# The gate's SiLU made per pair of tiles from a tanh and a VectorE product, in a fused Mamba and gated feed-forward block

## The chip, the cores and the metric

One core of a Trainium2 chip runs the whole program. The metric is the time of one execution on the device, in microseconds (us); less is better. Five engines take part: TensorE (PE in the profile) multiplies matrices and writes to PSUM, VectorE (DVE) and ScalarE (ACT) read and write both SBUF and PSUM, GpSimd (POOL) works in SBUF, and SyncE (SP) issues the transfers. Each engine works through its own instructions in order and waits on semaphores that the others count up.

## What is computed

The input is `x`, 4 sequences of 1024 tokens with 512 values each, in float32. Two blocks follow each other, each between two layer norms and with a residual:

```python
x = x + layernorm(mamba(layernorm(x)))
x = x + layernorm(ffn(layernorm(x)))

# mamba, with 1024 inner channels and 16 states per channel
hidden, gate = split(x @ W_in + b_in)
c     = silu(causal_depthwise_conv(hidden, 4 taps) + b_conv)
dt, B, C = split(c @ W_x);  delta = softplus(dt @ W_dt + b_dt)
h[t]  = exp(delta[t] * A) * h[t-1] + delta[t] * c[t] * B[t]
y[t]  = sum_n h[t] * C[t] + c[t] * d
out   = (y * silu(gate)) @ W_out + b_out

# ffn, with Hadamard transforms that the kernel folds into its weights first
out   = (silu(x @ Wg) * (x @ Wu)) @ Wd
```

The layer norms have no scale and no shift; their epsilon is 1e-5.

## The kernel before

`hadamard_block` folds the Hadamard transforms into the feed-forward weights and writes those to HBM. `fused_block` then does everything else and takes most of the time. It cuts the 4096 tokens into 16 chunks of 256 tokens, and the work of a chunk into 32 slots. The loop `run` goes over chunks `c` and slots `k`, on every engine separately; in each slot an engine's function `slot` issues what a table of slots names. Five chunks are in flight: `cur` (c) is scanned, `front` (c+1) is projected and convolved, `back` (c-1) is gated and projected out, `ff` (c-2) runs the feed-forward part, `fold` (c-3) finishes it. So the order of the work is written out by hand for each engine, and semaphores tie the engines together.

Two slots make one state `n` of the scan. In each slot ScalarE makes decays (`exps`, L831, exponentials written to PSUM), VectorE runs two scans (L1000) with other work between them, TensorE transposes the result into the PSUM tile `hT` (`turn_h`, L575), and VectorE adds it to an accumulator (`add_h`, L1008 and L1011). TensorE fills the rest of a slot with the input projection (`in_proj`, L588), the output projection (`out_proj`, L629 and L631), the x projection (L597, L603), and the feed-forward matmuls (`up_gate`, L645; `down`, L658).

The PSUM tile `pM`, 2 x 256 values per partition, is single: all projections of the Mamba block pass through it one after the other, in the order `M_SEQ`. TensorE counts `m_filled` when a use is written, and waits for `m_evac` (`begin_m`) before it writes the next one.

The gate of a chunk passes through `pM` in four pairs of tiles. TensorE writes pair 0 in slots 16 and 17, pair 1 in 18 and 19, pair 2 in 28 and 29, pair 3 in 30 and 31 (`PE_GATE`). ScalarE's `gates` (L840) adds the bias and copies the pair to the SBUF tile `gate`; it stands in slots 18, 20 and 30 (`ACT_GATE`) and, for pair 3, in slot 0 of the next chunk. In slot 3 of that chunk `gate_silu` (L845) makes the SiLU of the whole gate in place, 2048 values per partition; the exponentials need a table load before and after it. In slot 6 GpSimd's `gating` (L1177) multiplies it into y, and from slot 8 TensorE multiplies the product by `w_out`.

What follows these places in the order of their engines: on TensorE the next use of `pM` is pair 1 in slot 18 after pair 0, the x projection in slot 20 after pair 1, pair 3 in slot 30 after pair 2, and after pair 3 the first hidden pair of `front` in slot 0 (`PE_HID`), behind which `turn_f` (L557) stands in slot 1. On ScalarE `conv_silu` (L787) comes right behind `gates` in slot 18, and the first LayerNorm of the output (L746) behind it in slot 20. On VectorE the last work of each slot is `add_h`; slot 1 begins with a scan, then `f_low` (L1025) and `silu_up` (L1033, L1035).

The feed-forward part already makes its SiLU without a SiLU pass: `tanh` (L861) of half the gate, and then (tanh + 1) times the gate on VectorE (L1033). Its factor of a half is folded into a scale.

Of the kernel before, what the change touches and what calls it, by code (L numbers as in the profile page):

```python
# [6 lines left out]
ALU = mybir.AluOpType  # L7
# [215 lines left out]
def fused_block(nc, x, W, scratch_bc, scratch_ug, scratch_wd, out):  # L223
    ctx = ExitStack()
    with ctx:
# [24 lines left out]
        half_gate = sb("half_gate", [P, 2 * HT])  # L250

# [50 lines left out]
        tap_done = sem("tap_done"); tap_added = sem("tap_added"); conv_done = sem("conv_done"); gate_done = sem("gate_done")  # L302
# [216 lines left out]
        def _(pe):  # L519
# [100 lines left out]
            def out_proj(j, steps):  # L620
                for i in steps:
                    tb, dt = divmod(i, DT + 1)
                    if dt == 0:
                        begin_m(("out", j, tb))
                    if i == 0:
                        pe.wait_ge(y_gated, j + 1)
                    o = pM[:, :, :].rearrange("p a t -> p (a t)")
                    if dt < DT:
                        pe.matmul(o, gate[:, dt, tb * P:(tb + 1) * P], w_out[:, dt, :], start=(dt == 0), stop=False)  # L629
                    else:  # L630
                        pe.matmul(o, ones[:, :], b_out[:, :], start=False, stop=True).then_inc(m_filled, 1)  # L631
# [105 lines left out]
        def _(act):  # L737
# [96 lines left out]
            def gates(j, pair):  # L834
                if pair == 0 and j:
                    act.wait_ge(o_evac, TB * j)
                full(("gate", j, pair))
                for a in range(2):
                    dt = 2 * pair + a
                    e = act.activation(gate[:, dt, :], pM[:, a, :], ACT.Identity, bias=b_in[:, DT + dt:DT + dt + 1])  # L840
                e.then_inc(m_evac, 1)

            def gate_silu(j):
                act.wait_ge(m_evac, M_NO["gate", j, 3] + 1)
                act.activation(gate[:, :, :], gate[:, :, :], ACT.Silu).then_inc(gate_done, 1)  # L845
# [31 lines left out]
            def slot(c, k, cur, front, back, ff, fold):  # L877
# [24 lines left out]
                if k == 3 and back is not None:  # L902
                    gate_silu(back)
# [31 lines left out]
            def front0():  # L935
                act.wait_ge(loaded, 16 * NLOAD)
                act.activation(a_neg[:, :, :], a_neg[:, :, :], ACT.Exp).then_inc(setup_a, 1)
                normalise("x", xb, xb, 0, xn_done)
                xT(0)
                for pair in range(4):  # L940
                    hidden(0, pair)
                    for dt in (2 * pair, 2 * pair + 1):
                        conv_taps(0, dt)
                conv_silu(0)
                x_proj(0)
                turn_bc(0)
                for pair in range(4):
                    dt_proj(0, pair)
                softplus(0)
                normalise("x", xb, xb, 1, xn_done)  # L950
                act.wait_ge(setup_d, 2)
                first_decay(0)
# [4 lines left out]
        def _(dve):  # L957
# [78 lines left out]

            def slot(c, k, cur, front, back, ff, fold):
# [26 lines left out]
                elif n == 0 and back is not None:  # L1064
                    add_h(back, NST - 1, tb)

            def front0():
# [5 lines left out]
                dve.tensor_scalar(half_gate[:, :], half_gate[:, :], 0.5, None, ALU.mult).then_inc(setup_d, 1)  # L1073
                dve.wait_ge(setup_a, 1)
                dve.tensor_scalar(a_neg[:, :, :], a_neg[:, :, :], -1.0, None, ALU.mult).then_inc(setup_d, 1)
                x_stats(1)
# [4 lines left out]
        def _(pool):  # L1081
            def moments(w, j):
                wait_first(pool, mv_done[w], TB * (j + 1), pool_passed)
                pool.tensor_scalar(veps[w][:, :], mv[w][:, :, 1], EPS, 1.0, ALU.add, ALU.mult).then_inc(veps_done[w], 1)
# [78 lines left out]
            def decay0(c):  # L1163
# [4 lines left out]
                else:  # L1168
                    pool.wait_ge(setup_d, 2)
# [4 lines left out]
            def gating(j):  # L1174
                pool.wait_ge(y_skip, DT * (j + 1))
                pool.wait_ge(gate_done, j + 1)
# [139 lines left out]
```

## Time and profile before

| | before |
|---|---|
| time, median of 3 runs | 3085.69 us (3083.27 to 3087.45) |
| time of the profiled execution | 3081.18 us |
| its span, first to last instruction | 3079.3 us |
| TensorE, matmuls | 2651.4 us, 86% |
| VectorE | 2278.0 us, 74% |
| GpSimd | 2084.9 us, 68% |
| ScalarE | 1840.9 us, 60% |
| mean granted TensorE clock | 0.952 |

A share is the busy time over the span. Matmuls are pipelined and their ends are modelled, so a busy TensorE is not one at its peak. The share is a mean over stages with different limits: what a change in one stage is worth is read from the waits in that stage. Idle time of an engine off the chain costs nothing.

### The profile page before, as it was taken

The page shows a single profiled execution, that of the slowest core. Times are in us where ns is not written, and L with a number is a line of the kernel's source. Part 1 is how long each engine was busy: PE and PEld are TensorE (multiplying, and loading weights), DVE is VectorE, ACT ScalarE, POOL GpSimd, SP SyncE. Part 2 cuts the span into 40 slices and gives each one's busy share as a digit, 9 for nine tenths or more (in the row PEclk, how much of TensorE's full clock was granted, in tenths as well). Part 3 has the DMA queues.
Part 4 walks back from the last instruction along what each step waited for, and adds up shares of the span by engine and source line. Part 5 has one row for each costly group of instructions (what it writes and reads, how often), then busy time and mean ns, then how long its engine had stood idle before and what let it go on. Part 6 is the DMA issues. An engine that isn't in the chain of part 4 may idle for free.

```text
span 3079.3 us, 46415 instructions
## 1 busy us (share of the span) xinstructions
PE 2651.4 (86%) x16064; PEld 2235.2 (73%) x16064; DVE 2278.0 (74%) x2552; ACT 1840.9 (60%) x3968; POOL 2084.9 (68%) x1716
## 2 busy tenths in 40 slices
PE   2456777999898999999898989999998989988987
PEld 1145656787878788787878788787878787877776
DVE  7808898787787878788777878787877878788321
ACT  1247676667576766567675766666675767654221
POOL 5238797768686877768586867767686868776221
PEclk8767899999999999999999999999999999999999
DMA  5731114555555556555555555565565555545586
GB/s 223 270 117 59 49 54 157 184 188 205 185 188 193 204 187 207 175 207 201 180 196 190 197 198 197 185 209 191 189 206 185 188 194 197 199 168 206 194 295 232
DMA packets 163741, 573.60 MB, mean 186 GB/s; under 512 B 17458, under 2 KB 19891, under 8 KB 129716
## 3 DMA queue, kind: packets, MB, share of 16 engines
q1 hardware_dynamic: 163508, 570.64, 53.5%
q8 instruction: 129, 2.11, 0.3%
q14 instruction: 104, 0.85, 0.1%
HBM read 536.49 MB, written 34.08 MB: 185 GB/s over the span
## 4 chain that ended last, share of the span: by engine, by line
PE 58%; DVE 13%; ACT 13%; issue 5%; DMA 2%; POOL 1%; DVEq 0%; POOLq 0%; ACTq 0%; SPq 0%
PE pF L645 21%; PE hT L575 10%; PE pM L588 8%; PE pD L658 7%; PE pM L629 5%; DVE acc L1011 5%; DVE h L1000 4%; ACT decay L831 3%; PE pM L603 1%; PE pM L597 1%; DMA wug<-scratch_ug 1%; ACT tap L782 1%; DVE prod L1033 1%; ACT L831 1%; PE hT L567 1%
## 5 line engine op out<-in xcount | busy, mean ns | idle before, releaser
L1000 DVE TENSOR_TENSOR_SCAN h<-decay,dbx 128x512 f32<-128x512 f32 x1024 | 1215.4, 1209 | 367.1 <-ACT decay L831 305.3
L1130 POOL TENSOR_TENSOR dbx<-u,bb 128x2048 f32<-128x2048 f32 (+1 forms) x272 | 1177.1, 4328 | 131.7 <-DVE h L1000 129.7
L831 ACT ACTIVATE decay<-delta,a_neg 128x255 f32<-128x255 f32 x2048 | 874.8, 467 | 394.7 <-DVE h L1000 386.8
L645 PE MATMUL pF<-fxT_hi,wug 128*128 128x256 f32 x4096 | 830.5, 295 | 14.9 <-DMA wug<-scratch_ug 8.6
L575 PE MATMUL hT<-ident,h 128*128 128x128 f32 x4096 | 566.5, 284 | 219.2 <-DVE acc L1011 199.9
L575 PEld LDWEIGHTS hT<-ident,h 128*128 128x128 f32 x4096 | 488.1, 146 | 340.5 <-issue 261.7
L645 PEld LDWEIGHTS pF<-fxT_hi,wug 128*128 128x128 f32 x4096 | 683.7, 199 | 25.1 <-DMA wug<-scratch_ug 13.9
L1011 DVE SCALAR_TENSOR_TENSOR acc<-hT,bcT,acc 128x1024 f32<-128x1024 f32 x480 | 606.3, 1263 | 53.8 <-PE hT L575 53.5
L645 PE MATMUL pF<-fxT_lo,wug 128*128 128x256 f32 x2048 | 593.7, 290 | 0.0
L588 PE MATMUL pM<-xnT,w_in 128*128 128x256 f32 x2048 | 492.9, 385 | 8.1 <-ACT hid L769 3.4
L588 PEld LDWEIGHTS pM<-xnT,w_in 128*128 128x128 f32 x2048 | 376.5, 193 | 53.5 <-ACT hid L769 5.4
L645 PEld LDWEIGHTS pF<-fxT_lo,wug 128*128 128x128 f32 x2048 | 409.2, 200 | 0.3
L658 PE MATMUL pD<-wd,prod_hi 128*128 128x512 f32 x1024 | 359.4, 432 | 5.9 <-DMA wd<-scratch_wd 4.4
L1193 POOL TENSOR_TENSOR prod_lo<-prod,prod_hi 128x256 fp32r<-128x256 f32 x256 | 187.3, 732 | 174.8 <-ACT prod_hi L868 174.2
L1186 POOL TENSOR_TENSOR conv<-conv,tap 128x256 f32<-128x256 f32 x384 | 277.4, 728 | 34.4 <-ACT tap L782 14.2
L1116 POOL COPY carry<-h 128x8 f32<-128x8 f32 x192 | 37.0, 193 | 388.3 <-issue 211.4
L1033 DVE SCALAR_TENSOR_TENSOR prod<-th,pF 128x256 f32<-128x256 f32 x256 | 107.5, 420 | 250.9 <-ACT th L861 246.9
L861 ACT ACTIVATE th<-pF,half_gate 128x256 f32<-128x256 f32 x256 | 119.3, 466 | 278.0 <-PE pF L645 277.9
L868 ACT ACTIVATE prod_hi<-prod 128x256 fp32r<-128x256 f32 x256 | 105.2, 411 | 238.1 <-PE pD L658 212.3
L629 PE MATMUL pM<-w_out,gate 128*128 128x512 f32 x512 | 241.2, 594 | 0.0
L658 PEld LDWEIGHTS pD<-wd,prod_hi 128*128 128x128 f32 x1024 | 183.9, 190 | 72.0 <-issue 38.9
L658 PE MATMUL pD<-wd,prod_lo 128*128 128x512 f32 x512 | 202.3, 395 | 0.0
(108 smaller groups left out, 2519.3 us busy)
## 6 DMA issues: line engine op xcount, KB each, us to landing
wug<-scratch_ug SPq DMA_DIRECT2D x256, 1024.0 KB, 4.8
wd<-scratch_wd SPq DMA_DIRECT2D x256, 512.0 KB, 4.2
w_in<-in_W_in SPq DMA_DIRECT2D x256, 256.0 KB, 2.9
bb<-scratch_bc SPq DMA_DIRECT2D x128, 256.0 KB, 4.9
scratch_ug<-split_hi SPq DMA_DIRECT2D x8, 1024.0 KB, 6.2
scratch_ug<-split_lo SPq DMA_DIRECT2D x8, 1024.0 KB, 6.8
xb<-in_hidden_states SPq DMA_DIRECT2D x16, 512.0 KB, 5.0
xr<-in_hidden_states SPq DMA_DIRECT2D x16, 512.0 KB, 5.5
```

What stands on the lines that cost most here:

```text
L575: mm = pe.transpose(hT[:, dt * P:(dt + 1) * P], h[n % 2][:, dt, tb * P:(tb + 1) * P], ident[:, :])
L588: mm = pe.matmul(pM[:, a, :], w[:, kt, :], xnT[j % 2][:, kt, :], start=(kt == 0), stop=(kt == KT - 1))
L629: pe.matmul(o, gate[:, dt, tb * P:(tb + 1) * P], w_out[:, dt, :], start=(dt == 0), stop=False)
L645: mm = pe.matmul(pF[:, which, :], wug[no % 2][:, 2 * which + a, kt, :], fxT[b][:, kt, :], start=(kt == 0 and i == 0), stop=(kt == KT - 1 a ...
L658: mm = pe.matmul(pD[tb][:, :], split[a][:, tb * P:(tb + 1) * P], wd[no % 2][:, b, :], start=(ft == 0 and i == 0), stop=(ft == HT - 1 and i ...
L831: e = act.activation(da[q % 2][:, i, 1:], delta[c % 2][:, dt, 1:], ACT.Exp, scale=a_neg[:, dt, n:n + 1])
L1000: dve.tensor_tensor_scan(row(h[n % 2][:, tiles, :]), row(da[q % 2][:, :, :]), row(dbx[n % 2][:, tiles, :]), 0.0, ALU.mult, ALU.add).then_i ...
L1011: dve.scalar_tensor_tensor(acc[c % 2][:, tb, :], hT[:, :], cn, acc[c % 2][:, tb, :], ALU.mult, ALU.add).then_inc(acc_done, 1)
L1033: dve.scalar_tensor_tensor(prod[no % 2][:, :], th[:, :], 1.0, pF[:, 1, :], ALU.add, ALU.mult).then_inc(silu_done, 1)
L1130: pool.tensor_tensor(dbx[n % 2][:, tiles, :], u[:, tiles, :], rows, ALU.mult).then_inc(done if restarts(c) else prod_done, 1)
L1186: pool.tensor_tensor(conv[j % 2][:, dt, :], conv[j % 2][:, dt, :], tap[dt % 2][:, k, :], ALU.add).then_inc(tap_added, 1)
L1193: pool.tensor_tensor(prod_lo[no % 2][:, :], prod[no % 2][:, :], prod_hi[no % 2][:, :].bitcast(F32), ALU.subtract).then_inc(p_lo, 1)
```

## The change

The whole-gate SiLU in slot 3 goes away. Instead `gates` issues, behind the two copies with bias of a pair, two tanh of half the biased value, from `pM` back into `pM`. VectorE then makes (tanh + 1) times the copied pair in one instruction of 128x512, `gate_up`, at the end of slots 18, 20 and 30, and of slot 0 for pair 3. That is twice the SiLU. `m_evac` of a gate pair is now counted by this product on VectorE, no longer by the copy on ScalarE. The factor of two is left in: the output bias is doubled, and the LayerNorm behind it takes four times the epsilon. Two constants are made at the start on VectorE, and it waits there for the output weights' load before it doubles the bias; TensorE waits for that bias at its first use.

```diff
@@ pe: out_proj
+                        if j == 0:
+                            pe.wait_ge(setup_d, 4)
                         pe.matmul(o, ones[:, :], b_out[:, :], start=False, stop=True).then_inc(m_filled, 1)
@@ act: gates
                 for a in range(2):
                     dt = 2 * pair + a
-                    e = act.activation(gate[:, dt, :], pM[:, a, :], ACT.Identity, bias=b_in[:, DT + dt:DT + dt + 1])
-                e.then_inc(m_evac, 1)
-
-            def gate_silu(j):
-                act.wait_ge(m_evac, M_NO["gate", j, 3] + 1)
-                act.activation(gate[:, :, :], gate[:, :, :], ACT.Silu).then_inc(gate_done, 1)
+                    act.activation(gate[:, dt, :], pM[:, a, :], ACT.Identity, bias=b_in[:, DT + dt:DT + dt + 1])
+                for a in range(2):
+                    dt = 2 * pair + a
+                    e = act.activation(pM[:, a, :], pM[:, a, :], ACT.Tanh, scale=0.5, bias=half_b[:, DT + dt:DT + dt + 1])
+                e.then_inc(gate_tanh, 1)
@@ act: slot
-                if k == 3 and back is not None:
-                    gate_silu(back)
@@ dve
+            def gate_up(j, pair):
+                dve.wait_ge(gate_tanh, DT // 2 * j + pair + 1)
+                two = lambda t: t.rearrange("p a t -> p (a t)")
+                g = two(gate[:, 2 * pair:2 * pair + 2, :])
+                dve.scalar_tensor_tensor(g, two(pM[:, :, :]), 1.0, g, ALU.add, ALU.mult).then_inc(m_evac, 1)
@@ dve: slot
                     add_h(back, NST - 1, tb)
+                if k == 0 and back is not None:
+                    gate_up(back, 3)
+                if cur is not None and k in ACT_GATE:
+                    gate_up(cur, ACT_GATE[k])
@@ dve: front0
                 dve.tensor_scalar(half_gate[:, :], half_gate[:, :], 0.5, None, ALU.mult).then_inc(setup_d, 1)
+                dve.tensor_scalar(half_b[:, :], b_in[:, :], 0.5, None, ALU.mult).then_inc(setup_d, 1)
                 dve.wait_ge(setup_a, 1)
                 dve.tensor_scalar(a_neg[:, :, :], a_neg[:, :, :], -1.0, None, ALU.mult).then_inc(setup_d, 1)
+                dve.wait_ge(loaded_late, 16 * (NLATE + 1))
+                dve.tensor_scalar(b_out[:, :], b_out[:, :], 2.0, None, ALU.mult).then_inc(setup_d, 1)
                 x_stats(1)
@@ pool: moments
-                pool.tensor_scalar(veps[w][:, :], mv[w][:, :, 1], EPS, 1.0, ALU.add, ALU.mult).then_inc(veps_done[w], 1)
+                pool.tensor_scalar(veps[w][:, :], mv[w][:, :, 1], 4 * EPS if w == "o" else EPS, 1.0, ALU.add, ALU.mult).then_inc(veps_done[w], 1)
@@ pool: gating
                 pool.wait_ge(y_skip, DT * (j + 1))
-                pool.wait_ge(gate_done, j + 1)
+                pool.wait_ge(m_evac, M_NO["gate", j, 3] + 1)
                 pool.tensor_tensor(gate[:, :, :], conv[j % 2][:, :, :], gate[:, :, :], ALU.mult).then_inc(y_gated, 1)
```

## Rows read from the trace of the kernel before

**Rows 1.** The page: busy time by engine, and the chain's shares by engine.
```profile
PE 2651.4 (86%) x16064; PEld 2235.2 (73%) x16064; DVE 2278.0 (74%) x2552; ACT 1840.9 (60%) x3968; POOL 2084.9 (68%) x1716
...
PE 58%; DVE 13%; ACT 13%; issue 5%; DMA 2%; POOL 1%; DVEq 0%; POOLq 0%; ACTq 0%; SPq 0%
```

**Rows 2.** Groups on ScalarE: line, out<-in, shapes, count | busy us, mean ns | idle before.
```profile
L861 ACT ACTIVATE th<-pF,half_gate 128x256 f32<-128x256 f32 x256 | 119.3, 466 | 278.0 <-PE pF L645 277.9
...
L840 ACT ACTIVATE gate<-pM,b_in 128x256 f32<-128x256 f32 x128 | 52.4, 459 | 5.3 <-PE pM L588 5.3
...
L845 ACT ACTIVATE gate<-gate 128x2048 f32<-128x2048 f32 x16 | 30.6, 1912 | 0.2
```

**Rows 3.** Timeline of ScalarE, slots 3 and 4: start us, us, instruction.
```profile
1018.62 1.28 ACT L845 ACT_TABLE_LOAD   x1
...
1021.85 1.28 ACT L831 ACT_TABLE_LOAD   x1
1023.14 0.87 ACT L831 ACTIVATE decay<-delta,a_neg 128x255 f32<-128x255 f32 x2
```

**Rows 4.** Timeline of VectorE, slot 4; brackets at a line's end would show a wait.
```profile
1025.39 2.33 DVE L1000 TENSOR_TENSOR_SCAN h<-decay,dbx 128x512 f32<-128x512 f32 x2
```

**Rows 5.** Timeline of ScalarE, slot 0.
```profile
1003.89 0.81 ACT L840 ACTIVATE gate<-pM,b_in 128x256 f32<-128x256 f32 x2
```

**Rows 6.** Groups on VectorE: products that take one operand from PSUM.
```profile
L1033 DVE SCALAR_TENSOR_TENSOR prod<-th,pF 128x256 f32<-128x256 f32 x256 | 107.5, 420 | 250.9 <-ACT th L861 246.9
...
L159 DVE SCALAR_TENSOR_TENSOR split_lo<-had_ps,su_ug,split_hi 128x512 fp32r<-128x512 f32 x32 | 23.2, 746 | 6.7 <-ACT split_hi L216 5.3
```

**Rows 7.** Timeline of VectorE: slots 31, 0, 1, 19 and 20.
```profile
995.29 0.42 DVE L1033 SCALAR_TENSOR_TENSOR prod<-th,pF 128x256 f32<-128x256 f32 x1 [1.64 <-ACT th L861]
...
1005.54 1.26 DVE L1011 SCALAR_TENSOR_TENSOR acc<-hT,bcT,acc 128x1024 f32<-128x1024 f32 x1
...
1008.89 1.29 DVE L1025 TENSOR_TENSOR fxT_lo<-hT,fxT_hi 128x512 fp32r<-128x512 f32 x2 [0.95 <-ACT fxT_hi L760]
...
1102.81 1.22 DVE L1000 TENSOR_TENSOR_SCAN h<-decay,dbx 128x512 f32<-128x512 f32 x1 [3.68 <-ACT decay L831]
...
1109.35 1.26 DVE L1011 SCALAR_TENSOR_TENSOR acc<-hT,bcT,acc 128x1024 f32<-128x1024 f32 x1
```

**Rows 8.** The chain that ended last, in order of time: slots 30, 0 and 18.
```profile
989.10 0.14 issue
...
991.18 3.56 PE pF L645 x24
...
1003.61 2.88 PE pF L645 x24
...
1096.54 0.82 ACT gate L840 x2
1097.38 1.28 ACT L787
```

**Rows 9.** Timelines of TensorE and VectorE, slot 0 of chunk 1.
```profile
357.11 3.72 PE L588 MATMUL pM<-xnT,w_in 128*128 128x256 f32 x16 [1.15 <-ACT gate L840]
...
357.89 1.26 DVE L1011 SCALAR_TENSOR_TENSOR acc<-hT,bcT,acc 128x1024 f32<-128x1024 f32 x1
```

**Rows 10.** Timeline of TensorE, slots 30, 20 and 24; brackets: idle us before, and releaser.
```profile
989.24 1.94 PE L575 MATMUL hT<-ident,h 128*128 128x128 f32 x8 [2.21 <-DVE acc L1011]
...
1107.33 1.06 PE L575 MATMUL hT<-ident,h 128*128 128x128 f32 x8 [1.74 <-DVE acc L1011]
...
1111.10 1.03 PE L597 MATMUL pM<-conv,w_x 128*128 128x256 f32 x4
...
1129.66 1.94 PE L575 MATMUL hT<-ident,h 128*128 128x128 f32 x8 [2.89 <-DVE acc L1011]
```

**Rows 11.** Timeline of GpSimd at the end of the set-up.
```profile
223.37 0.63 POOL L1170 TENSOR_TENSOR da<-a_neg,delta 128x128 f32<-128x128 f32 x1 [25.78 <-ACT delta L813]
```

**Rows 12.** A stretch: busy of PE, PEld, DVE, ACT, POOL; granted clock; DMA share; GB/s.
```profile
989.30:992.70 3.40, 3.40 (x17) 3.40 (x18) 3.40 (x4) 2.34 (x6) 1.44 (x1) 0.51 0.57 198
```

More of the change, by code:

```diff
@@ L250, in fused_block @@
         half_gate = sb("half_gate", [P, 2 * HT])
+        half_b = sb("half_b", [P, 2 * DT])
         xb = sb("xb", [P, TB, DM])
@@ L301, in fused_block @@
         m_filled = sem("m_filled"); m_evac = sem("m_evac")
-        tap_done = sem("tap_done"); tap_added = sem("tap_added"); conv_done = sem("conv_done"); gate_done = sem("gate_done")
+        tap_done = sem("tap_done"); tap_added = sem("tap_added"); conv_done = sem("conv_done"); gate_tanh = sem("gate_tanh")
         bc_stored = sem("bc_stored")
@@ L950, in front0 @@
                 normalise("x", xb, xb, 1, xn_done)
-                act.wait_ge(setup_d, 2)
+                act.wait_ge(setup_d, 3)
                 first_decay(0)
@@ L1168, in decay0 @@
                 else:
-                    pool.wait_ge(setup_d, 2)
+                    pool.wait_ge(setup_d, 3)
                 pool.tensor_tensor(da0[:, :, :], a_neg[:, :, :].rearrange("p d n -> p n d"),
```

## Prediction

> **What bounds the kernel now.** I read the page first [rows 1]: TensorE is busy for 86% of the span, and in the chain of work that ended last it holds 58%, VectorE and ScalarE 13% each. So TensorE's own order of work sets the time, broken by hand-overs to the other two. Then I read the groups of ScalarE instructions [rows 2]: the whole-gate SiLU is 16 instructions of 1.91 us, the gate's evacuation 128 of 0.46 us. Neither says whether anybody waits for them. For that I read one chunk in the middle of the run engine by engine, chunk 5, whose gate belongs to chunk 4. There are 16 chunks of 32 slots, and the chain is much the same in twelve of them (3 to 14).
>
> The SiLU stands in slot 3. Its table load starts at 1018.62, the load back to the exponentials at 1021.85, and the next decay at 1023.14 [rows 3]. That is a block of 4.5 us on ScalarE. But the two scans that need those decays start only at 1025.39, and their row carries no wait [rows 4]: VectorE was busy with other work until then. So the block has some 2 us of cover, and SiLU is on no step of the chain. The chain does run through the places to which the new work goes: slot 0, where the last gate pair is evacuated, and slot 18, where the first one is.
>
> **What is removed.** 16 blocks of 4.5 us on ScalarE, 72 us of engine time (two loads and a pass of 1.91 us each). By the wait-free scans of rows 4 I cost the removal at nothing: what is late there is VectorE and then TensorE, which no longer changes. GpSimd's product of gate and y comes three slots later in its own order and now waits for the last pair product instead, which is done earlier; nothing.
>
> **What is added.** Per chunk and pair two tanh on ScalarE and one product of 128x512 on VectorE; and, above all, TensorE may refill the pair's PSUM tile only when VectorE has made the product, not when ScalarE has read the tile.
>
> The tanh: the same shape from PSUM to SBUF takes 0.47 us alone [rows 2]. The write goes to PSUM here; no row has that for tanh, and the evacuations' 0.46 is the nearest. In a pair the second starts 0.36 us after the first, since two evacuations stand as one row of 0.81 us [rows 5]; so I take 0.72 us for two, and 0.93 as the upper end. The product: the nearest row of 128x512 with one operand in PSUM takes 0.75 us, and twice the 128x256 product with tanh, 0.42, is 0.84 [rows 6]; I take 0.75, for it is the same size.
>
> Slot 0, pair 3. ScalarE evacuates the pair at 1003.89 [rows 5], so its tanh end at about 1005.4. VectorE is by then in its accumulation, from 1005.54 to 1006.80 [rows 7], and the product stands behind that in its queue: it ends at 1007.5. TensorE ends its up and gate matmuls (1003.61 + 2.88) at 1006.49 [rows 8] and goes straight to the first hidden pair, which needs the PSUM tile. With 0.14 us from VectorE's end to TensorE's start, as at 989.10 [rows 8], it starts at 1007.6. That is 1.1 us of new TensorE idle time. Queued behind it on TensorE is the transpose of the feed-forward input, and the chain goes through it: ScalarE's evacuation, for which VectorE's low part at 1008.89 waits [rows 7], tanh, scan, accumulation, transposes. I find no slack behind it that could give the time back. On VectorE itself the product fits in the 0.95 us that it waited before the low part. 14 chunks (1 to 14) have a front and a back chunk: 14 x 1.1 = 15.4 us. In chunk 1 nothing covers the wait: TensorE took the tile at 357.11 and VectorE's accumulation ended at 359.15 [rows 9], so with the product and the semaphore it is 360.0, 2.9 us instead of 1.1: 1.8 more.
>
> Slot 18, pair 0. ScalarE evacuates at 1096.54, and at 1097.38 loads the table for the convolution's SiLU; both are steps of the chain [rows 8], and VectorE's scan waits 3.68 us for the decays behind it [rows 7]. The tanh go between: +0.72 us on the chain. The product itself falls in those 3.68 us, and TensorE's wait for it lies ahead of the 1.74 us that it waits for VectorE anyway [rows 10]. 14 chunks (in chunk 0 GpSimd is the later one): 10.1 us.
>
> Slot 20, pair 1, all moved on by 0.72: VectorE's accumulation starts at 1109.35 [rows 7] and now ends at 1111.3, the product at 1112.0, with the semaphore 1112.15. TensorE wants the tile at about 1112.0 (its row says 1111.10, and the first one overlaps what stood before it [rows 10]): 0.15 us, 14 times, 2.1 us. Slot 30, pair 2: VectorE then waits 1.64 us for a tanh [rows 7], which hides a product of 0.75: nothing; were that cover gone, 0.75 x 14 = 10.5.
>
> Chunks 0 and 1 have no feed-forward work and VectorE is their bound; four products could stand in the open, 3.0 us, or none; I take 1.5. In the set-up VectorE now waits until the output weights are loaded, with the statistics of chunk 1 queued behind it and GpSimd's and ScalarE's normalisation steps behind those. TensorE's first x projection already waits for the same load, and GpSimd's next work after these steps comes at 223.37, after 25.78 us of waiting [rows 11]: nothing. The doubled bias and the fourfold epsilon replace constants: nothing.
>
> Sum without the clock: 15.4 + 1.8 + 10.1 + 2.1 + 1.5 = 30.9 us.
>
> **The clock.** After a TensorE idle time of 2.21 us (at 989.24) and one of 2.89 us (at 1129.66) the eight transposes took 1.94 us, after one of 1.74 us (at 1107.33) 1.06 [rows 10]. In the stretch after the first the granted clock is 0.51, the level of 1.2 GHz [rows 12]. Its price: 0.88 us on the transposes, and 3.56 against 2.88 on the 24 matmuls behind them [rows 8], 1.56 in all. Each of the twelve middle chunks has these two stretches now. The change lengthens the idle time of 1.74 us by the 0.72 less what TensorE loses just ahead of it, 0.2 or so: to 2.2 to 2.5 us, between a length that was followed by the low clock and one that wasn't. Whether it drops cannot be read from one alignment; I take half of the twelve, 6 x 1.5 = 9 us. The page "TensorE: Matmul & The Clock Gate" of the Trainium skill, section "HAM oscillation — how this bites in real kernels", says that waits which bring the low clock back charge it in every iteration; that speaks against this change, and the first rival below is that case.
>
> **How the numbers follow.** The profiled execution took 3081.2 us with a span of 3079.3; the median of the runs is 4.5 us above it. 3081.2 + 30.9 + 9 = 3121.1, and on the median 3085.7 + 39.9 = 3125.6.
>
> **Rivals.**
> 1. The longer wait of slot 20 drops the clock in every middle chunk: 12 x 1.5 instead of 6 x 1.5, 3134.6; with tanh pairs at 0.93 and the product at 0.84 some 7 more, 3142. For it: 2.21 us were enough. Against: where the idle time falls in time differs from chunk to chunk once the chunks get longer.
> 2. The waits move the old idle times so that one of the two slow stretches of each chunk falls away: 3085.7 + 30.9 - 12 x 1.5 = 3098.6. For it: 2.21 us is near the edge. Against: these two idle times themselves don't shrink.
> 3. The slot 0 wait is given back later, on an engine that has slack I overlooked: 3085.7 + 30.9 - 15.4 - 1.8 = 3099.4 without the clock.
> 4. Faster: the SiLU block does hold up the scans. ScalarE is then the later one in slot 4, and removing its 4.5 us shows. It decides from the point at which the decays come after VectorE's own work, that is if the 2 us of cover of rows 3 and 4 were used up in most chunks. At its whole price 16 x 4.5 = 72 us: 3085.7 + 30.9 - 72 = 3044.6. For it: ScalarE's share of the chain. Against: scans that don't wait. The page "ScalarE: Activation LUTs" of the Trainium skill, section "What ACT_TABLE_LOAD costs", gives about 2.66 us for a switch, with a drain, so 7.2 us for this block and some 115 us in all; here a load takes 1.28 us and the next instruction starts 10 ns after it [rows 3].
> 5. No difference: all new waits find cover, 3081 to 3091.
>
> **Chances.** Forecast 0.55, from 3116.6 (no more slow stretches) to 3134.6; rival 1 beyond that 0.08; rival 2 0.15; rival 3 0.10; rival 4 0.06; rival 5 0.06. A change under 0.2% cannot be told from none here. Slower is 0.88, same 0.06, faster 0.06. The range that leaves out rivals 4 and 5 and the far end of rival 1 is 3098 to 3142.
>
> **What would show it.** TensorE's wait for the first hidden pair should name VectorE's product, 14 times and 1.1 us each. The rows of slot 18 should show the table load 0.72 us later behind the gate's evacuation, the same scan waiting longer. TensorE's stretches at the low clock should be two or three to a chunk. A middle chunk should take some 2 to 3.5 us more. Scans of slot 4 that start earlier than before would prove me wrong, as would products that start long after their tanh, with VectorE as the new bound.

## The result, and the profile after

The changed kernel takes 3144.2 us (median of 4 runs, 3140.2 to 3148.2), the kernel before 3084.5 us beside it (3083.3 to 3087.5). The ratio is 1.0192 with a 95% interval of 1.0174 to 1.0210. The change costs 60 us; the forecast was 40, and the time lies 2 us above the range. The profiled run of after has a span of 3138.4 us against 3079.3, so the traces show 59.1 us.

The page of after first: busy time by engine, and the shares of the chain that ended last (answers rows 1).

```profile
PE 2683.3 (85%) x16064; PEld 2261.1 (72%) x16064; DVE 2317.8 (74%) x2618; ACT 1813.2 (58%) x4049; POOL 2084.0 (66%) x1716
...
PE 57%; DVE 14%; ACT 13%; issue 6%; DMA 2%; POOL 1%; DVEq 0%; POOLq 0%; ACTq 0%; SPq 0%
```

ScalarE has 28 us less to do and VectorE 40 us more, and neither says why the kernel is slower: TensorE is busy for 32 us longer with the same 16064 matmuls, at a mean granted clock of 0.943 instead of 0.952, and the other 27 us are idle time of TensorE. The groups of the new work (columns as in rows 2):

```profile
L843 ACT ACTIVATE gate<-pM,b_in 128x256 f32<-128x256 f32 x128 | 52.4, 459 | 7.3 <-PE pM L589 7.3
...
L846 ACT ACTIVATE pM<-pM,half_b 128x256 f32<-128x256 f32 x128 | 51.4, 443 | 0.0
...
L1042 DVE SCALAR_TENSOR_TENSOR gate<-pM,gate 128x512 f32<-128x512 f32 x64 | 43.7, 682 | 0.0
```

A tanh written back to PSUM takes 443 ns and a product 682 ns. The prediction had 0.47 and 0.75 us for them.

To find the place I cut both spans at the same event (to within 0.2 us), the start of ScalarE's copy of gate pair 0 in slot 18: from chunk 0 to chunk 2, from there to chunk 14, and the rest. Windows of before, then of after (length, busy time of PE, PEld, DVE, ACT, POOL, granted clock, DMA share, GB/s):

```profile
296.60:583.80 287.20, 225.29 (x1263) 177.32 (x1262) 244.38 (x247) 199.98 (x428) 227.78 (x187) 0.95 0.30 100
583.80:2636.10 2052.30, 1908.37 (x11979) 1644.05 (x11978) 1618.14 (x1849) 1350.12 (x2941) 1513.77 (x1275) 0.98 0.57 194
2636.10:3079.30 443.20, 380.60 (x2378) 326.92 (x2376) 231.55 (x310) 173.45 (x371) 190.74 (x164) 0.95 0.61 218
```

```profile
297.40:602.10 304.70, 235.93 (x1261) 187.02 (x1261) 249.90 (x255) 196.02 (x438) 227.65 (x187) 0.90 0.29 94
602.10:2692.30 2090.20, 1928.23 (x11978) 1659.91 (x11977) 1646.88 (x1897) 1328.18 (x3001) 1512.80 (x1275) 0.97 0.55 190
2692.30:3138.40 446.10, 381.10 (x2380) 327.18 (x2378) 236.34 (x318) 171.51 (x382) 190.85 (x164) 0.95 0.61 217
```

The start-up gives 0.8 us, the first two periods 17.5, the twelve middle ones 37.9 (3.16 each), the rest 2.9. The forecast, cut the same way, had 6.4 for the first two periods, 32.6 for the middle ones and 1 for the rest. The surprise is in the first two periods, where the clock falls from 0.95 to 0.90: of their 17.5 us, 10.6 are longer busy time of TensorE for the same work and 6.9 idle time. VectorE is busy 5.5 us longer there, so its own added work can be no more than a third of the loss. These are TensorE's rows there (start us, us, instruction, idle before and what ended it):

```profile
302.20 2.07 PE L589 MATMUL pM<-xnT,w_in 128*128 128x256 f32 x4 [3.72 <-DVE gate L1042]
312.24 1.13 PE L598 MATMUL pM<-conv,w_x 128*128 128x256 f32 x4 [1.97 <-DVE gate L1042]
...
351.70 2.07 PE L589 MATMUL pM<-xnT,w_in 128*128 128x256 f32 x4 [2.64 <-DVE gate L1042]
...
365.05 5.64 PE L589 MATMUL pM<-xnT,w_in 128*128 128x256 f32 x16 [3.85 <-DVE gate L1042]
```

All eight hand-overs of the first two gates look like that: 2.0 to 3.9 us each, 24.6 in sum. In before the matmul that answers the first of these rows has no wait, and only two of the eight waited, 1.15 us [rows 9] and 1.16:

```profile
297.53 1.13 PE L588 MATMUL pM<-xnT,w_in 128*128 128x256 f32 x4
```

The idle time grew by much less than these waits, since some of them stand in place of others, for VectorE's accumulation, that TensorE had there before. The matmuls behind the waits are slow too: the sixteen that took 3.72 us in rows 9 take 5.64 here. In the whole run TensorE names VectorE's product like this (us in total, times, longest):

```profile
PE pM L589 <- DVE gate L1042: 31.6, 18, 3.9
...
PE pM L598 <- DVE gate L1042: 4.8, 2, 2.9
```

Eight of these 20 waits are those of the first two gates. The other twelve are the foreseen ones, in slot 0 of the middle chunks. TensorE's rows of one middle chunk, slot 0 (the first hidden pair, behind the matmuls that end rows 8's slot 0) and slot 20 (it answers the 1.74 us of rows 10):

```profile
1034.85 1.13 PE L589 MATMUL pM<-xnT,w_in 128*128 128x256 f32 x4 [0.98 <-DVE gate L1042]
...
1136.67 1.69 PE L576 MATMUL hT<-ident,h 128*128 128x128 f32 x8 [2.25 <-DVE acc L1011]
```

VectorE's rows of slots 0 and 18 (they answer rows 7), and ScalarE's of slot 18 (rows 8):

```profile
1032.94 1.26 DVE L1011 SCALAR_TENSOR_TENSOR acc<-hT,bcT,acc 128x1024 f32<-128x1024 f32 x1
1034.12 0.68 DVE L1042 SCALAR_TENSOR_TENSOR gate<-pM,gate 128x512 f32<-128x512 f32 x1
...
1037.52 1.29 DVE L1025 TENSOR_TENSOR fxT_lo<-hT,fxT_hi 128x512 fp32r<-128x512 f32 x2 [1.59 <-ACT fxT_hi L763]
...
1132.15 1.23 DVE L1000 TENSOR_TENSOR_SCAN h<-decay,dbx 128x512 f32<-128x512 f32 x1 [3.78 <-ACT decay L834]
```

```profile
1125.19 0.82 ACT L843 ACTIVATE gate<-pM,b_in 128x256 f32<-128x256 f32 x2
1125.90 0.81 ACT L846 ACTIVATE pM<-pM,half_b 128x256 f32<-128x256 f32 x2
1126.73 1.28 ACT L790 ACT_TABLE_LOAD   x1
```

The product queues behind the accumulation, TensorE waits 0.98 us for it, and the low part of the feed-forward input waits 1.59 us instead of 0.95. In slot 18 the table load starts 1.54 us behind the copy instead of 0.84 [rows 8]: the tanh pair costs 0.70 on the chain. In slot 20 the idle time is 2.25 us, and the clock falls behind it. Three stretches at the 1.2 GHz level, in slot 30 ahead of chunk 5 and in its slots 20 and 24, where before had two (columns as in rows 12):

```profile
1017.40:1020.70 3.30, 3.30 (x18) 3.30 (x17) 3.30 (x5) 2.32 (x6) 0.80 (x1) 0.51 0.43 158
1136.90:1140.20 3.30, 3.30 (x18) 3.30 (x17) 3.30 (x4) 3.30 (x9) 3.30 (x1) 0.51 0.70 267
1160.80:1164.10 3.30, 3.30 (x18) 3.30 (x17) 3.30 (x4) 1.86 (x5) 3.30 (x1) 0.51 0.14 48
```

Ten of the twelve middle periods have three such stretches; in before one has. By the page "TensorE: Matmul & The Clock Gate" of the Trainium skill, section "HAM oscillation — how this bites in real kernels", a recurring wait charges the low clock in every iteration; the trace agrees in these ten chunks and not in the other two. For slot 20 has an idle time of 2.25 to 2.29 us in all twelve, and behind two of them (2.25 and 2.26 us) the clock stayed up.

### The profile page after: what moved, and what is told of

It reads as the page before. It is cut to its first block, busy times and chain, and to the rows that moved or that the text cites. A ratio compares the mean times of both kernels' runs of the same rounds, so it can differ in the third digit from the quotient of the medians.

```text
span 3138.4 us, 46562 instructions
## 1 busy us (share of the span) xinstructions
PE 2683.3 (85%) x16064; PEld 2261.1 (72%) x16064; DVE 2317.8 (74%) x2618; ACT 1813.2 (58%) x4049; POOL 2084.0 (66%) x1716
## 4 chain that ended last, share of the span: by engine, by line
PE 57%; DVE 14%; ACT 13%; issue 6%; DMA 2%; POOL 1%; DVEq 0%; POOLq 0%; ACTq 0%; SPq 0%
PE pF L648 20%; PE hT L576 10%; PE pM L589 9%; PE pD L661 6%; PE pM L630 5%; DVE acc L1011 5%; DVE h L1000 4%; ACT decay L834 3%; PE pM L598 2%; PE pM L604 2%; ACT tap L785 1%; DVE prod L1033 1%; DMA wug<-scratch_ug 1%; ACT L834 1%; ACT th L863 1%
## 5 line engine op out<-in xcount | busy, mean ns | idle before, releaser
L648 PE MATMUL pF<-fxT_hi,wug 128*128 128x256 f32 x4096 | 845.6, 299 | 18.9 <-DMA wug<-scratch_ug 12.2
L648 PEld LDWEIGHTS pF<-fxT_hi,wug 128*128 128x128 f32 x4096 | 696.8, 203 | 29.2 <-DMA wug<-scratch_ug 17.8
L648 PE MATMUL pF<-fxT_lo,wug 128*128 128x256 f32 x2048 | 601.1, 293 | 0.0
L589 PE MATMUL pM<-xnT,w_in 128*128 128x256 f32 x2048 | 503.0, 390 | 37.4 <-DVE gate L1042 31.6
L648 PEld LDWEIGHTS pF<-fxT_lo,wug 128*128 128x128 f32 x2048 | 417.0, 204 | 0.3
```

Of the source, the lines that this page charges most:

```text
L589: mm = pe.matmul(pM[:, a, :], w[:, kt, :], xnT[j % 2][:, kt, :], start=(kt == 0), stop=(kt == KT - 1))
L648: mm = pe.matmul(pF[:, which, :], wug[no % 2][:, 2 * which + a, kt, :], fxT[b][:, kt, :], start=(kt == 0 and i == 0), stop=(kt == KT - 1 a ...
```

## The experiments

The theory after the result: three additive causes, (1) the hand-over of the tile through VectorE's queue, in slot 0 of each chunk, (2) the same in all pairs of the first two gates, (3) the tanh pair of slot 18 on the chain; each with clock behind it. The rivals: that SiLU's removal is worth something and hides a larger loss; that the product loads VectorE; that the clock is the greater part and follows the idle time of slot 20 alone. Times are medians; each run stands against runs of the kernel before on the same chip. Where I speak of a chunk's length, it runs from one pair-0 copy to the next, as in the windows above.

**The SiLU pass alone, taken out of before.**

```diff
-                if k == 3 and back is not None:
-                    gate_silu(back)
...
-                pool.wait_ge(gate_done, j + 1)
+                pool.wait_ge(m_evac, M_NO["gate", j, 3] + 1)
```

> The kernel before without the SiLU pass and its table loads (the gate stays plain; nothing takes the pass's place). If the block of 4.5 us in slot 3 is covered, the time stays within 3 us of 3084.5. If it held up the scans of slot 4, it falls by up to 72 us, to 3012 to 3060.

3081.8 against 3083.0 us, ratio 0.9996 (0.9987 to 1.0006). With some 70 us less for ScalarE to do (busy 1771.1 us instead of 1840.9) the time doesn't move. So there was nothing to win, and the fourth rival falls. (An estimate from the figure of the page "ScalarE: Activation LUTs" of the Trainium skill, section "What ACT_TABLE_LOAD costs", is some 115 us of ScalarE's time for these blocks; here ScalarE's busy time shows 70, and off the chain neither counts.)

**The tanh pair of slot 18 alone, added to before** (SiLU stays, and ScalarE hands the tile back behind the tanh).

```diff
+                if pair == 0:
+                    for a in range(2):
+                        e = act.activation(pM[:, a, :], pM[:, a, :], ACT.Tanh, scale=0.5, bias=b_in[:, DT + a:DT + a + 1])
                 e.then_inc(m_evac, 1)
```

> The kernel before, with the two tanh of pair 0 alone added in slot 18 (written back to PSUM, where nobody reads them; the SiLU pass stays). If ScalarE's path in slot 18 is what costs, each of 14 chunks is 0.72 us longer, 10 us in all; if the longer wait of TensorE in slot 20 also brings the low clock there, up to 12 x 1.5 = 18 us more: 3094 to 3113 us. If the hand-over of the PSUM tile through VectorE makes the whole loss, nothing: 3084 to 3088 us.

3103.5, ratio 1.0067 (1.0052 to 1.0082): 20.5 us. The middle chunks alternate between 171.6 us with two slow stretches (stretches at the 1.2 GHz level) and 173.1 with three. Two neighbours (columns as in the windows above):

```profile
931.90:1103.50 171.60, 158.91 (x1001) 136.94 (x1000) 134.86 (x155) 113.22 (x248) 125.95 (x110) 0.98 0.57 194
1103.50:1276.70 173.20, 160.51 (x1001) 138.28 (x1000) 134.98 (x155) 113.12 (x248) 127.73 (x116) 0.97 0.56 192
```

So a slow stretch costs 1.5 us; the twelve periods are 15.8 us longer in sum, five more slow stretches than before make 7.5 of it, and the remaining 8.3 are 0.69 a chunk, the tanh pair itself. The idle time of slot 20 is 2.44 or 2.45 us in all twelve chunks, and the clock falls behind six of them only: its length alone does not decide.

**After without that tanh pair.**

```diff
-                for a in range(2):
+                for a in range(2 if pair else 0):
```

> The changed kernel without the two tanh of pair 0 (its product takes the plain gate for the tanh, so that the gate has another value). If the longer idle time of TensorE in slot 20 brings the third slow stretch, both go: 0.72 x 14 = 10 us and 12 x 1.5 = 18 us, about 3116 us, and the middle chunks have two stretches at the low clock. If the slow stretch comes from elsewhere, from the slot 0 wait or the product, only the 10 us go: about 3134 us with three.

3128.8, ratio 1.0149 (1.0129 to 1.0169): 15 us better than after. The idle time of slot 20 is down to 1.55 us, and the clock stays up there. Yet in the profiled run ten of the twelve middle periods still have three slow stretches. The third has moved. Pieces of its chain (start us, us, what), then two windows:

```profile
1135.74 2.87 PE pF L648 x24
...
1145.46 3.69 PE pM L604 x32
1149.14 4.29 PE pF L648 x24
```

```profile
1145.50:1149.10 3.60, 3.60 (x32) 3.60 (x31) 2.41 (x2) 1.16 (x3) 3.46 (x4) 0.93 0.43 146
1149.20:1152.40 3.20, 3.20 (x17) 3.20 (x18) 0.00 (x0) 0.00 (x0) 0.69 (x1) 0.56 0.00 0
```

It comes behind 32 matmuls of 32 columns on which TensorE was busy without a gap, and the 24 matmuls behind them take 4.29 us instead of 2.87. In after, the same 24 behind the same 32 took 2.97:

```profile
1152.23 2.97 PE pF L648 x24
```

So the idle time of slot 20 is not what decides by itself: with 1.55 us of it a slow stretch came some 13 us later in the chunk. This speaks against the rival that ties the clock to slot 20 alone. The profiled run is the longest of its four (3137.5 us, granted clock 0.941; the others 3125.7 to 3129.7, 0.943 or 0.944), so the usual run may have fewer of these stretches. But the run below with products and no tanh, profiled at its median, has a slow stretch at this place in eleven of the twelve periods.

**Product ahead of the accumulation** (the two swapped in VectorE's order, in each slot that has both).

```diff
+                if k == 0 and back is not None:
+                    gate_up(back, 3)
+                if cur is not None and k in ACT_GATE:
+                    gate_up(cur, ACT_GATE[k])
                 if n and cur is not None:
                     add_h(cur, n - 1, tb)
...
-                if k == 0 and back is not None:
-                    gate_up(back, 3)
-                if cur is not None and k in ACT_GATE:
-                    gate_up(cur, ACT_GATE[k])
```

> The changed kernel with the product ahead of the accumulation in slots 0, 18, 20 and 30. In slot 0 the product then ends at some 1006.4 on the old time line, before TensorE asks for the tile at 1006.5: the 1.1 us of 14 chunks and part of the first chunks' wait go, 3144 - 15 - 6 = 3123 us; up to 18 us more where the idle time of slot 20 shrinks too. If the product's own time is what costs, it stays within 5 us of 3144, or is slower by the accumulation's delay.

3130.0, ratio 1.0151 (1.0134 to 1.0168): 14 us better than after. TensorE's wait for the product is gone from slot 0 of the middle chunks; these six are left, with two ahead of the x projection, all in the first chunks:

```profile
PE pM L589 <- DVE gate L1042: 12.4, 6, 2.7
```

Its first two periods and its middle ones:

```profile
299.60:598.90 299.30, 234.63 (x1262) 185.61 (x1261) 250.05 (x255) 196.48 (x439) 227.50 (x187) 0.91 0.29 96
598.90:2684.10 2085.20, 1931.33 (x11978) 1663.65 (x11977) 1648.25 (x1897) 1329.00 (x3002) 1514.60 (x1275) 0.97 0.56 191
```

By the traces each of the two gains some 5 us on after. In the middle chunks twelve waits of 0.98 us are gone, 11.8 us in sum, but TensorE is busy 3 us longer than in after and idles some 4 us more elsewhere; so a wait alone does not tell what its removal wins.

**ScalarE hands the tile back** (after, with the product reading the gate twice from SBUF, and no longer the tanh).

```diff
-                e.then_inc(gate_tanh, 1)
+                e.then_inc(m_evac, 1)
...
-                dve.scalar_tensor_tensor(g, two(pM[:, :, :]), 1.0, g, ALU.add, ALU.mult).then_inc(m_evac, 1)
+                dve.scalar_tensor_tensor(g, g, 1.0, g, ALU.add, ALU.mult).then_inc(gate_made, 1)
```

> The changed kernel with all of its work, but ScalarE hands the PSUM tile back behind its tanh, and VectorE's product takes the copied gate as both of its operands, so the gate's value is another one. If TensorE's wait for the product makes the loss of slot 0 and of the first three chunks, some 15 us and 12 us go away: about 3117 us, with the 0.72 us of slot 18 and the third slow stretch left. If the product's own time on VectorE is what costs, or ScalarE's tanh alone, it stays at 3140 or more.

3152.9, ratio 1.0227 (1.0212 to 1.0242): slower than after, a miss. TensorE's waits for the gate are gone, but the product is now another instruction. The group, and GpSimd's and VectorE's rows of one slot 0:

```profile
L1042 DVE SCALAR_TENSOR_TENSOR gate<-gate 128x512 f32<-128x512 f32 x64 | 90.7, 1418 | 0.0
```

```profile
1021.74 4.57 POOL L1144 TENSOR_TENSOR dbx<-u,bb 128x2048 f32<-128x2048 f32 x1
...
1023.80 3.06 DVE L1042 SCALAR_TENSOR_TENSOR gate<-gate 128x512 f32<-128x512 f32 x1
```

With both operands in SBUF it stands until GpSimd's instruction ends at 1026.31, and ends 0.55 us after that. With one operand in PSUM (after) it takes 0.68 us in the same slot beside the same GpSimd product. GpSimd's row there:

```profile
1032.06 4.56 POOL L1144 TENSOR_TENSOR dbx<-u,bb 128x2048 f32<-128x2048 f32 x1
```

In the middle chunks the run says nothing on the hand-over, since it put a new cost in place of the old one. In the first two periods it does:

```profile
296.80:590.90 294.10, 231.38 (x1263) 181.23 (x1262) 260.48 (x255) 196.49 (x439) 229.33 (x187) 0.93 0.30 98
```

VectorE is busy 16 us longer than in before and the tanh are there, yet without TensorE's waits for the gate the two periods lose 6.9 us instead of 17.5.

**Pair 3 handed back through VectorE, without tanh or product**, first by a tiny instruction on another tile (in before, behind slot 0's accumulation).

```diff
-                e.then_inc(m_evac, 1)
+                e.then_inc(gate_copied if pair == 3 else m_evac, 1)
...
+                if k == 0 and back is not None:
+                    dve.wait_ge(gate_copied, back + 1)
+                    dve.tensor_scalar(gate_no[:, :], half_gate[:, 0:2], 1.0, None, ALU.mult).then_inc(m_evac, 1)
```

> The kernel before, with one thing changed: the tile of pair 3 is handed back by a tiny VectorE instruction behind the accumulation of slot 0, not by ScalarE's copy. No tanh, no product, the SiLU pass stays. If the wait in slot 0 is a cost of its own, TensorE idles some 0.4 us more there in the middle chunks (the product's 0.68 us lies not ahead of it) and 2 to 3 us in chunks 1 and 2: 6 + 5, 3090 to 3097 us. If the low clock, not the wait, makes the loss of slot 0, it stays within 3 us of 3083.

3145.0, ratio 1.0189 (1.0168 to 1.0209): a miss again, for the same reason. GpSimd's row, VectorE's tiny instruction and TensorE's row of one slot 0:

```profile
1023.72 4.54 POOL L1134 TENSOR_TENSOR dbx<-u,bb 128x2048 f32<-128x2048 f32 x1
...
1025.79 2.49 DVE L1069 TENSOR_SCALAR gate_no<-half_gate 128x2 f32<-128x2 f32 x1
...
1028.34 1.67 PE L589 MATMUL pM<-xnT,w_in 128*128 128x256 f32 x4 [2.79 <-DVE gate_no L1069]
```

Two elements per partition take 2.49 us: they end with GpSimd's instruction, which ends at 1028.26. Hence the same with an instruction of the product's own shape and operands, which leaves the gate as it is:

```diff
+                    dve.scalar_tensor_tensor(g, two(pM[:, :, :]), 0.0, g, ALU.mult, ALU.add).then_inc(m_evac, 1)
```

> The kernel before with the hand-over of pair 3 alone: an instruction of VectorE with the product's shape and operands (the tile times zero plus the gate, so the gate keeps its value) stands behind the accumulation of slot 0 and hands the tile back; no tanh, the SiLU pass stays. The wait that I priced is then alone: 1.0 us in each of 14 chunks, 3 us more in chunks 1 and 2, that is 17 to 20 us at an unchanged clock, 3101 to 3106 us. If each new idle time costs twice itself by what follows in the clock, 3115 to 3125 us. If the wait is given back, 3086 us or less.

3113.5, ratio 1.0095 (1.0078 to 1.0112): 27 us, between the two expectations. The wait is that of after, 0.98 us in the middle chunks:

```profile
PE pM L588 <- DVE gate L1070: 19.4, 14, 3.9
```

The twelve middle periods are 25.2 us longer in sum; eight of them have a third slow stretch, where before has one, which makes 7 x 1.5 = 10.5, and the rest is 14.7 / 12 = 1.2 a chunk. So the slot 0 wait is passed on whole, and the third rival falls. Here too the third slow stretch is the one behind the 32-column matmuls.

**All tanh, no product; and the product, no tanh** (the first made from before, with ScalarE handing the tile back behind the tanh and no SiLU pass; the second from after).

```diff
-                    e = act.activation(gate[:, dt, :], pM[:, a, :], ACT.Identity, bias=b_in[:, DT + dt:DT + dt + 1])
+                    act.activation(gate[:, dt, :], pM[:, a, :], ACT.Identity, bias=b_in[:, DT + dt:DT + dt + 1])
+                for a in range(2):
+                    dt = 2 * pair + a
+                    e = act.activation(pM[:, a, :], pM[:, a, :], ACT.Tanh, scale=0.5, bias=b_in[:, DT + dt:DT + dt + 1])
                 e.then_inc(m_evac, 1)
...
-                if k == 3 and back is not None:
-                    gate_silu(back)
```

> All eight tanh of the changed kernel, with the tile handed back by ScalarE behind them; no product on VectorE and no SiLU pass, so that the gate stays plain. If the tanh cost only in slot 18, it is the first experiment again: 20 us, 3103 us (plus up to 5 in the first three chunks). If the tanh of the other pairs cost too, through TensorE's wait for ScalarE, 3110 us or more.

```diff
-                for a in range(2):
-                    dt = 2 * pair + a
-                    e = act.activation(pM[:, a, :], pM[:, a, :], ACT.Tanh, scale=0.5, bias=half_b[:, DT + dt:DT + dt + 1])
                 e.then_inc(gate_tanh, 1)
```

> The complement: all products on VectorE and their hand-over of the tile, no tanh at all (the product takes the plain projection for it, so the gate has another value). If hand-over and tanh add up to the loss of some 60 us, it is 60 - 20 = 40 us here: 3124 us. If the clock makes the parts worth less together than alone, 3130 to 3140 us.

3108.5, ratio 1.0073 (1.0057 to 1.0089), and 3133.4, ratio 1.0158 (1.0143 to 1.0173): 22 and 47 us. The tanh of all four pairs cost little more than that of slot 18 alone (20.5), so the other three lie beside other work. The product with its hand-over through VectorE is the larger part. The two add up to 69 us where after has 60: together they cost less than one by one.

**The hand-over in the first two gates alone** (in before, with the neutral instruction of above for every pair).

```diff
-                e.then_inc(m_evac, 1)
+                e.then_inc(gate_copied if j < 2 else m_evac, 1)
```

> The kernel before with the hand-over through VectorE only in the gates of chunks 0 and 1 (all four pairs, with the neutral instruction of the product's shape, so the gate keeps its value); no tanh, the SiLU pass stays, all later chunks are as before. If TensorE's waits for VectorE in the first two gates (2 to 3.9 us each in the changed kernel) make its loss there, which was 17.5 us from slot 18 of chunk 0 to that of chunk 2, 11 to 18 us are lost here: 3095 to 3104 us. If that loss needs the tanh, or is the 3.8 us that I had priced for the hand-overs there, 3086 to 3091 us.

3098.4, ratio 1.0041 (1.0026 to 1.0056): 11.9 us by the medians; its profiled run is 17.2 us longer than the profiled run of before, which was one of the shorter ones there. Its windows, as above:

```profile
296.70:600.90 304.20, 235.99 (x1261) 187.15 (x1261) 249.77 (x255) 200.07 (x428) 227.91 (x187) 0.90 0.28 94
600.90:2653.40 2052.50, 1908.28 (x11980) 1644.05 (x11979) 1618.69 (x1849) 1351.87 (x2942) 1515.40 (x1275) 0.98 0.57 194
```

The first two periods take 304.2 us, as in after (304.7; before 287.2), the others what they took before (2052.3). So by the traces eight hand-overs and the clock behind them are the whole of the 17 us; neither the tanh nor the other chunks are needed for it. The neutral instructions themselves are some 5.4 us of VectorE's busy time in it (249.77 against 244.38). The medians differ by 5 us less than these traces, and no trace shows why.

**Two ways to spare the costs.** First, product ahead of the accumulation, and pair 0 copied earlier in slot 18:

```diff
+                if k == 18 and cur is not None:
+                    gates(cur, 0)
                 if k >= 2 and ff is not None:
...
-                if cur is not None and k in ACT_GATE:
+                if cur is not None and k in ACT_GATE and k != 18:
                     gates(cur, ACT_GATE[k])
```

> The changed kernel, correct, with the product ahead of the accumulation and with pair 0's copies and tanh ahead of the high part in slot 18, where ScalarE idles 0.78 us. If the 0.72 us of slot 18 and the wait of slot 0 are the causes in the middle chunks, both are gone: 3130 us of the variant with the product first, less 10 to 20: 3110 to 3120 us, and the middle chunks are near 171 us. If the tanh cost wherever they stand, it stays near 3130.

3100.3, ratio 1.0048 (1.0033 to 1.0063): 44 us better than after, and below what was expected. The middle chunks are back at 171 us (three at 172.6), the twelve together 5.8 us longer than before; the first two periods are still 12.9 us longer. Second, the whole gate's tanh in slot 3 into two free SBUF tiles, with two products of 128x1024 at the ends of slots 4 and 5 and the copies handing the tile back as before:

```diff
+                for i, t in enumerate((ob, fo)):
+                    act.activation(t[:, :, :].rearrange("p a m -> p (a m)"),
+                                   gate[:, 4 * i:4 * (i + 1), :].rearrange("p d t -> p (d t)"), ACT.Tanh, scale=0.5).then_inc(gate_tanh, 1)
...
+                if k in (4, 5) and back is not None:
+                    gate_up(back, k - 4)
```

> The same arithmetic away from the PSUM tile: the copies hand it back as in the kernel before, the tanh of the whole gate stands in slot 3 where the SiLU pass stood (two instructions into SBUF tiles that are free there, no table load), and VectorE makes two products of 128x1024 at the end of slots 4 and 5. If place and hand-over make the loss, not the arithmetic, the time lies near that of the kernel before, plus what two products of 1.3 us push aside on VectorE: 3083 to 3110 us. If VectorE's extra work of 40 us is the loss, 3120 us or more. No less than 3080, as nobody waits for the SiLU pass.

3099.8, ratio 1.0050 (1.0035 to 1.0066). TensorE no longer waits for VectorE's gate, but GpSimd does, with its gating product (us in total, times, longest):

```profile
POOL gate L1199 <- DVE gate L1052: 77.1, 16, 6.0
```

GpSimd's share of the chain rises from 1% to 6%. VectorE is busy 2311.6 us here, nearly as long as in after (2317.8), and the loss is 14 us instead of 60: VectorE's load as such is not the main cause. Neither version is faster than before, and by the run without SiLU there was next to nothing to win: the pass that they replace costs nothing that the runs could tell from noise.

## Why the prediction was right, and where it was wrong

- **SiLU's removal at nothing: right.** Taken out alone it is worth 0.9996 of the time.
- **Slot 0, 1.1 us a chunk: right.** TensorE's row shows 0.98, and the hand-over alone 1.2 a chunk with what follows from it.
- **Slot 18, 0.72 us: right.** 0.70 on the chain, 0.69 a chunk in the run with this tanh pair alone. The scan's wait grew by only 0.10, because the product fills the gap, as foreseen.
- **Slot 20, 0.15 us of waiting for the tile: not there.** No middle chunk has such a wait. The idle time of TensorE there, forecast as 2.2 to 2.5 us, came out as 2.25.
- **Slot 30, the set-up, the doubled bias: right.** No wait for pair 2 in the middle chunks; and though VectorE waits long for the output weights, chunk 0's copy of pair 0 starts less than 1 us later:

```profile
DVE b_out L1089 <- DMA w_out<-in_W_out: 33.5, 1, 33.5
```

- **The clock, half of the twelve middle chunks: too few.** Ten have a third slow stretch where one had before, so 9 x 1.5 = 13.5 us more instead of 9. The middle periods without the clock are 37.9 - 13.5 = 24.4 us longer; the steps gave 23.6 (1.97 a chunk), with some luck, since slot 20's 1.8 us are in it and are not there. Nine more is half way between the forecast's six and the twelve of the first rival, a drop in every chunk. But that rival's mechanism is only part of it: without the longer idle time of slot 20 a slow stretch came at another place of the chunk.
- **Chunks 0 and 1: the step that failed.** It says that these chunks "have no feed-forward work and VectorE is their bound", and prices the products there as VectorE time, 1.5 us, with 1.8 for slot 0 of chunk 1, and the clock there at nothing. The products are some 5.5 us of VectorE's time. But where VectorE is the engine that is behind, TensorE's next tile comes at the end of VectorE's queue: up to 3.9 us late, at eight places, of which I had worked out one, and the clock falls behind these waits. With the recurring steps of these two periods the forecast was 6.4 us; 17.5 are measured, of which 10.6 are TensorE's longer busy time at the lower clock, and the run with the hand-over in these two gates alone gives 17.0. The row that showed it was there: rows 9 have TensorE taking the tile at 357.11, while VectorE's accumulation ends at 359.15, and I read them for chunk 1's slot 0 only. There the wait of 2.9 us more that I worked out came as 2.7 (3.85 instead of 1.15).

The two mis-sized terms, 11 us and 5 us, with 2 us more in the rest and 1 in the start-up, make up the 19 us between the forecast (39.9) and the traces (59.1). What stays open is what brings the clock down: the runs show it behind idle times of 2.2 to 2.9 us and behind the 32-column matmuls, in one chunk and not in another with the same idle times and matmuls.

## What to carry to other kernels

When a buffer's release moves from one engine to another, price the new releaser's queue at every place where the buffer is handed over, and above all in the stretches where that engine is the bound: there everything behind the hand-over waits for its backlog. A pass that no one waits for is worth nothing, however long (here 70 us of ScalarE's time): take it out alone first, one run, before writing what shall replace it. And count the clock with each new wait of TensorE: here a slow stretch cost 1.5 us, more than the wait of 0.98 us that came once a chunk.

## What the runs showed of the hardware that was not expected

- **GpSimd holds up some of VectorE's instructions until its own ends.** 128x2 in SBUF took 0.16 us at best and 2.49 in the median of sixteen, and a 128x512 product of two SBUF operands 0.68 at best and 3.06 in slot 0; the two rows end 0.02 and 0.55 us behind GpSimd's instruction of 4.54 or 4.57 us. The same product with an operand in PSUM took 0.68 beside one of 4.56. The page "SBUF — State Buffer" of the Trainium skill, section "Who interferes with whom", states it: VectorE and GpSimd share a pair of ports under an exclusive lock, which a VectorE instruction needs for a second SBUF input, and an operation such as tensor_scalar in its fast modes. The runs agree, and with them the PSUM operand of this change is a good choice in itself.
- **The low clock came without idle time just ahead of it.** In the run without slot 18's tanh, behind 32 matmuls of 32 columns in which the profile shows TensorE busy throughout (the ends of matmuls are modelled), the granted clock was 0.56 in the next 3.2 us, and 24 matmuls took 4.29 us instead of 2.87.
- **A tanh from PSUM back to PSUM costs no more than one to SBUF** (443 against 466 ns [rows 2]), and the two of a pair overlap: 0.81 us as one row.
